# Attention: seven of a group's 48 maximum pieces placed behind the two projections of the second half; the later stages' turns as loops

**Profiler page.** One profiled execution on the slowest core, in us unless ns is written; L12 is line 12 of the kernel. 1 busy time (PEld: TensorE's weight loads), 2 busy tenths in 40 slices (PEclk: granted clock), 3 DMA queues, 4 the chain that ended last, 5 costly groups with the idle time before them and its releaser, 6 DMA issues. The chain is left out here.

```text
span 4677.8 us, 57925 instructions
## 1 busy us (share of the span) xinstructions
PE 3975.8 (85%) x21463; PEld 2576.9 (55%) x21463; DVE 2854.9 (61%) x4125; ACT 2252.7 (48%) x4040; POOL 2062.2 (44%) x1028
## 2 busy tenths in 40 slices
PE   8999999999968999799999189999999996994661
PEld 4444444444427777665666077777777775781220
DVE  2553563554533222246878699999999997583115
ACT  1332332333332222234454299999999997331110
POOL 4330331321101221102222399999999997431230
PEclk8999999999979999899999599999999998996885
DMA  3122211221130101122222322312231212556997
GB/s 117 46 55 64 73 35 57 73 66 41 40 121 25 37 18 37 58 99 89 102 87 93 109 101 73 109 52 94 73 109 48 98 37 74 195 196 215 290 292 238
DMA packets 186774, 448.57 MB, mean 96 GB/s; under 512 B 18209, under 2 KB 19873, under 8 KB 185985
## 3 DMA queue, kind: packets, MB, share of 16 engines
q1 hardware_dynamic: 164016, 376.33, 24.2%
q0 software_dynamic: 18256, 60.19, 4.5%
q10 hardware_dynamic: 4224, 8.39, 0.5%
HBM read 266.31 MB, written 127.94 MB: 84 GB/s over the span
## 5 line engine op out<-in xcount | busy, mean ns | idle before, releaser
L1417 POOL TENSOR_TENSOR sc_hb<-sc_w,sc_b_all 128x2048 f32<-128x2048 f32 x256 | 1157.5, 4556 | 34.0 <-DMA sc_b_all<-bc_d 17.0
L1451 ACT ACTIVATE sc_decay<-sc_dt,sc_a_neg 128x512 f32<-128x512 f32 x1024 | 826.3, 807 | 38.0 <-DVE sc_hb L1556 33.7
L1441 ACT ACTIVATE sc_h_T<-sc_turn,sc_c_col 128x512 f32<-128x512 f32 x1024 | 816.6, 798 | 2.6 <-PE sc_turn L1489 2.0
L1489 PE MATMUL sc_turn<-sc_ident,sc_hb 128*128 128x128 f32 x4096 | 660.0, 284 | 119.0 <-ACT sc_h_T L1441 54.9
L1489 PEld LDWEIGHTS sc_turn<-sc_ident,sc_hb 128*128 128x128 f32 x4096 | 442.0, 141 | 346.8 <-ACT sc_h_T L1441 220.1
L1556 DVE TENSOR_TENSOR_SCAN sc_hb<-sc_decay,sc_hb 128x512 f32<-128x512 f32 x512 | 603.0, 1217 | 12.7 <-POOL sc_hb L1417 6.2
L1556 DVE TENSOR_TENSOR_SCAN sc_hb<-sc_decay,sc_state,sc_hb 128x512 f32<-128x512 f32 x512 | 609.0, 1265 | 0.4 <-issue 0.3
L1495 PE MATMUL sc_y_acc<-sc_ident,sc_h_T 128*128 128x128 f32 x4096 | 598.6, 273 | 0.0
L343 ACT ACTIVATE at_probs<-at_sc_T 128x512 f32<-128x512 f32 (+3 forms) x768 | 328.2, 501 | 349.7 <-PE at_sc_T L431 291.7
L1495 PEld LDWEIGHTS sc_y_acc<-sc_ident,sc_h_T 128*128 128x128 f32 x4096 | 478.4, 141 | 0.1
L518 DVE TENSOR_REDUCE at_part_max<-at_misc 128x1 f32<-128x512 f32 (+3 forms) x512 | 277.4, 585 | 129.0 <-PE at_misc L401 80.0
(11 more groups left out here) (257 smaller groups left out, 6987.2 us busy)
## 6 DMA issues: line engine op xcount, KB each, us to landing
ex_w<-in_w SPq DMA_DIRECT2D x32, 1536.0 KB, 11.3
sc_b_all<-bc_d SPq DMA_DIRECT2D x32, 1024.0 KB, 12.3
ex_w<-in_w SPq DMA_DIRECT2D x32, 768.0 KB, 15.0
at_q_st<-at_high SPq DMA_DIRECT2D x128, 128.0 KB, 3.4
sz_d<-fr_sz SPq DMA_DIRECT2D x64, 256.0 KB, 2.0
xs_d<-fr_xs SPq DMA_DIRECT2D x64, 256.0 KB, 2.0
dt_d<-fr_soft SPq DMA_DIRECT2D x64, 256.0 KB, 2.1
sc_dt<-dt_d SPq DMA_DIRECT2D x16, 1024.0 KB, 5.1
```

The costliest lines, as they stand in the source:

```text
L1417: pool.tensor_tensor(hb[:, n % STATE_SLOTS], w[:, i % 2], b_all[:, i // 2, n].unsqueeze(1).broadcast_to([P, GROUP, CHUNK]), ALU.mult)\
L1441: act.activation(h_T[:, (n * BLOCKS + k) % TURN_SLOTS], turn_b[k % 2][:], ACT.Copy, scale=c_col[:, i // 2, k, n:n + 1]).then_inc(h_T_done, 1)
L1451: act.activation(decay[c % 2][:], dt[:, i % 2, c], ACT.Exp, scale=a_neg[:, i % 2 * GROUP + c, n:n + 1]).then_inc(decay_done, 1)
L1489: last = pe.transpose(turn_b[k % 2][:, c], hb[:, n % STATE_SLOTS, c, k * P:(k + 1) * P], ident[:])
```

**Timings so far.**

| | us |
|---|---|
| Median of 3 runs | 4675.94 (4671.53 to 4683.64) |
| The profiled execution's own time | 4679.54 |
| Its span | 4677.8 |
| PE busy (TensorE products) | 3975.8 (85%) |
| DVE busy (VectorE) | 2854.9 (61%) |
| ACT busy (ScalarE) | 2252.7 (48%) |
| POOL busy (GpSimd) | 2062.2 (44%) |
| Instructions | 57925 |

**Computes.**

```python
x = L0_attn_x                                   # (4, 1024, 512)
x = _layernorm(x + _L0_attn_ref(x, Wq, Wk, Wv, Wo))     # causal attention, 16 heads of 32, RoPE on q and k
x = _layernorm(x + _L0_ffn_ref(x, w1, w2, w3))          # sigmoid(x1) * x2, ternary weights, hidden 1408
x = _layernorm(x + _L1_attn_ref(x, ...))                # convolution, selective scan with 16 states, 1024 channels
x = _layernorm(x + _L1_ffn_ref(x, ...))                 # 64 experts of 192, each token to 8 of them
...
def _L0_attn_ref(x, Wq, Wk, Wv, Wo):
    q, k, v = (proj(Wq), proj(Wk), proj(Wv))
    q = _apply_rope(q, cos, sin)
    k = _apply_rope(k, cos, sin)
    scores = einsum('bhqd,bhkd->bhqk', q, k) / sqrt(dh)
    scores = where(causal, scores, finfo.min)
    probs = softmax(scores, axis=-1)
    attn = einsum('bhqk,bhkd->bhqd', probs, v)
    return einsum('bsi,oi->bso', attn.transpose(0, 2, 1, 3).reshape(B, S, D), Wo)
```

**Patch.** Stage A1 is split in two, A1q and A1k, with a new stage behind each: X0 with three pieces of the next group's maxima behind the query projection, X1 with four behind the key projection. The rounds 4 to 8 have two, two, one, one and one piece fewer. In the feed-forward, front, routing and expert stages, the turns of GpSimd, ScalarE, TensorE and VectorE become loops of the engine, with their counter in a register (17 `Fori` in all; the diff below shows some of them, cut to the changed lines).

```diff
@@ -74,11 +74,13 @@
     STACK_DMAS, STACK_DMAS_POOL = 2 * (PARTS - 1) * HG, 2 * HG
 
 
-    PIECES_IN = [0, 0, 0, 4, 5, 8, 8, 8, 8, 7, 0, 0]
+    PIECES_IN = [0, 0, 0, 4, 3, 6, 7, 7, 7, 7, 0, 0]
+    EXTRA, EXTRA_ROUND = (3, 4), 4
     ROW_ROUND = 10
     HIGH_STEP = 2
     MISC, SC = 3, 3
-    assert sum(PIECES_IN) == len(PIECES) and len(PIECES_IN) == ROUNDS
+    assert sum(PIECES_IN) + sum(EXTRA) == len(PIECES) and len(PIECES_IN) == ROUNDS
+    assert len(STEPS[0]) == EXTRA_ROUND
 
     def round_of(ci, step):
 
@@ -88,8 +90,13 @@
     def pieces_of(ci, step):
 
         r, r0 = round_of(ci, step) % ROUNDS, round_of(ci, 0) % ROUNDS
-        first = sum(PIECES_IN[:r])
-        return [(n, n - sum(PIECES_IN[:r0])) for n in range(first, first + PIECES_IN[r])]
+        first, first_0 = (sum(PIECES_IN[:x]) + (sum(EXTRA) if x >= EXTRA_ROUND else 0) for x in (r, r0))
+        return [(n, n - first_0) for n in range(first, first + PIECES_IN[r])]
+
+    def extra_pieces(part):
+
+        first = sum(PIECES_IN[:EXTRA_ROUND]) + sum(EXTRA[:part])
+        return [(first + k, k) for k in range(EXTRA[part])]
 
     def schedule(last):
 
@@ -101,14 +108,14 @@
         stages, u = [], 0
         order = []
         for g in range(GROUPS):
-            order += [("A0", g + 2), ("C", g * QB), ("A1", g + 2), ("C", g * QB + 1)]
+            order += [("A0", g + 2), ("C", g * QB), ("A1q", g + 2), ("X0", g), ("A1k", g + 2), ("X1", g), ("C", g * QB + 1)]
         for stage, i in order + [("D", 0), ("V", 0)]:
-            if last and (stage[0] == "A" and i >= GROUPS or stage == "V"):
+            if last and (stage[0] == "A" and i >= GROUPS or stage == "V" or stage[0] == "X" and i == GROUPS - 1):
                 continue
             stages.append((stage, i, u))
             if stage == "C" and not (last and i // QB == GROUPS - 1):
                 u += sum(len(pieces_of(i, s)) for s in range(len(STEPS[i % QB]))) + i % QB
-            u += {"V": QT, "A0": 2, "A1": 2, "C": 0, "D": QT}[stage]
+            u += {"V": QT, "A0": 2, "A1q": 1, "A1k": 1, "X0": EXTRA[0], "X1": EXTRA[1], "C": 0, "D": QT}[stage]
         return stages, u
 
     n_uses = schedule(False)[1]
@@ -277,7 +284,7 @@
 
             def turn(b, last):
                 for stage, i, u in schedule(last)[0]:
-                    if stage == "A1":
+                    if stage == "A1k":
                         rotate(b, i)
 
                         pool.wait_ge(pv_done, b * TURN_ROUNDS + (i - 1) * ROUNDS + 2)
@@ -298,12 +305,12 @@
             act.sem_inc(exp_done, HG)
             act.wait_ge(const_made, CONSTANTS)
 
-            def take(b, j, half, u):
+            def take(b, j, half, u, both=range(2)):
 
                 if half == 0 and u != LEAD_A[0]:
 
                     act.wait_ge(low_done, 2 * (b * GROUPS + j))
-                for qk in range(2):
+                for qk in both:
                     act.wait_ge(misc_full, filled(b, u + qk))
                     act.activation(raw[:, qk, half * BANK:(half + 1) * BANK], misc[bank_of(b, u + qk)][:],
                                    ACT.Copy).then_inc(misc_free[bank_of(b, u + qk)], 1)
@@ -327,8 +334,12 @@
 
             def turn(b, last):
                 for stage, i, u in schedule(last)[0]:
-                    if stage[0] == "A":
-                        take(b, i, int(stage[1]), u)
+                    if stage == "A0":
+                        take(b, i, 0, u)
+                    if stage == "A1q":
+                        take(b, i, 1, u, (0,))
+                    if stage == "A1k":
+                        take(b, i, 1, u - 1, (1,))
                     if stage == "V":
                         take_values(b, u)
                     if stage == "C":
@@ -370,9 +381,9 @@
             pe.wait_ge(loaded, 32)
             pe.wait_ge(const_made, CONSTANTS)
 
-            def project(b, j, half, u):
-
-                for qk in range(2):
+            def project(b, j, half, u, both=range(2)):
+
+                for qk in both:
                     pe.wait_ge(misc_free[bank_of(b, u + qk)], emptied(b, u + qk - MISC))
                     for k in range(KD):
                         last = pe.matmul(misc[bank_of(b, u + qk)][:], (w_q, w_k)[qk][:, k, (j % GROUPS) * P:(j % GROUPS + 1) * P],
@@ -469,7 +480,13 @@
                         if stage == "A0" and i == GROUPS:
 
                             pe.wait_ge(x_T_loaded, 16 * (b + 2))
-                        project(b, i, int(stage[1]), u)
+                        if stage == "A0":
+                            project(b, i, 0, u)
+                        else:
+                            project(b, i, 1, u - "qk".index(stage[2]), ("qk".index(stage[2]),))
+                    if stage[0] == "X":
+                        for n, v in extra_pieces(int(stage[1])):
+                            piece(b, i + 1, n, u + v)
                     if stage == "V":
                         values_of(b, u)
                     if stage == "C":
@@ -499,15 +516,15 @@
         @block.vector
         def _(dve):
             dve.sem_inc(block_done, 1)
-            def exchange(b, j, u):
-
-                if u != LEAD_A[0] + 2:
+            def exchange(b, j, us):
+
+                if us[0] != LEAD_A[0] + 2:
 
                     for done, dmas in ((stacked, STACK_DMAS), (stacked_p, STACK_DMAS_POOL)):
                         dve.wait_ge(done[(j - 1) % 2], 16 * dmas * (b * (GROUPS // 2) + (j - 1) // 2 + 1))
-                for qk in range(2):
-
-                    dve.wait_ge(misc_free[bank_of(b, u + qk)], emptied(b, u + qk))
+                for qk, u in enumerate(us):
+
+                    dve.wait_ge(misc_free[bank_of(b, u)], emptied(b, u))
                     dve.sem_inc(passed, 1)
                     dve.stream_shuffle(swap[:, qk, :], raw[:, qk, :], mask=[p ^ 1 for p in range(32)]).then_inc(swapped, 1)
 
@@ -526,8 +543,11 @@
 
             def turn(b, last):
                 for stage, i, u in schedule(last)[0]:
-                    if stage == "A1":
-                        exchange(b, i, u)
+                    if stage == "A1k":
+                        exchange(b, i, (u - 1 - EXTRA[0], u))
+                    if stage[0] == "X":
+                        for n, v in extra_pieces(int(stage[1])):
+                            piece_max(b, n, u + v)
                     if stage == "C":
                         g, qb = divmod(i, QB)
                         if not (last and g == GROUPS - 1):
@@ -656,7 +676,7 @@
-            for pair in range(0, CHUNKS // 2):
+            with pool.Fori(0, CHUNKS // 2) as pair:
...
@@ -708,7 +728,7 @@
-            for pair in range(0, CHUNKS // 2 - 1):
+            with act.Fori(0, CHUNKS // 2 - 1) as pair:
...
@@ -776,7 +796,7 @@
-            for pair in range(0, CHUNKS // 2 - 1):
+            with pe.Fori(0, CHUNKS // 2 - 1) as pair:
...
@@ -849,7 +869,7 @@
-            for pair in range(0, CHUNKS // 2 - 1):
+            with dve.Fori(0, CHUNKS // 2 - 1) as pair:
...
@@ -1017,7 +1037,7 @@
-            for b in range(0, B - 1):
+            with pool.Fori(0, B - 1) as b:
...
@@ -1191,7 +1211,7 @@
-            for b in range(1, B):
+            with pe.Fori(1, B) as b:
...
@@ -1795,7 +1815,7 @@
-            for b in range(1, B - 1):
+            with act.Fori(1, B - 1) as b:
...
@@ -2097,7 +2117,7 @@
-            for q in range(1, PAIRS // TURN - 1):
+            with pool.Fori(1, PAIRS // TURN - 1) as q:
...
@@ -2109,7 +2129,7 @@
-            for q in range(0, PAIRS // TURN):
+            with pe.Fori(0, PAIRS // TURN) as q:
...
@@ -2213,7 +2233,7 @@
-            for q in range(1, PAIRS // TURN):
+            with dve.Fori(1, PAIRS // TURN) as q:
...
```

More of the change, by code:

```diff
@@ L208, in turn @@
                 for stage, i, u in schedule(last)[0]:
-                    if stage == "A1" and i == GROUPS - 1 and not last:
-                        sp.wait_ge(misc_full, filled(b, u + 1))
+                    if stage == "A1k" and i == GROUPS - 1 and not last:
+                        sp.wait_ge(misc_full, filled(b, u))
                         load_x_T(b + 1)
@@ L560, in _ @@
             for j in range(2):
-                exchange(0, j, LEAD_A[j] + 2)
+                exchange(0, j, (LEAD_A[j] + 2, LEAD_A[j] + 3))
             for n in range(len(PIECES)):
@@ L1122, in _ @@
             turn(0, first=True)
-            for b in range(1, B):
+            with act.Fori(1, B) as b:
                 turn(b)
@@ L1268, in _ @@
             turn(0, first=True)
-            for b in range(1, B):
+            with dve.Fori(1, B) as b:
                 turn(b)
@@ L2039, in _ @@
             act.wait_ge(const_made, 4)
-            for q in range(0, PAIRS // TURN):
+            with act.Fori(0, PAIRS // TURN) as q:
                 for s in range(TURN):
```

**Effect.** Slower: a run takes 1.2% more time than it did.

The changed kernel takes 4725.24 us (median of 4, 4717.83 to 4731.19) against 4674.05 us of the kernel before: a ratio of 1.0115, 95% interval 1.010 to 1.013. It is 51 us slower. The profiled execution has a span of 4720.7 us, with a mean granted clock of 0.924 (0.932 before).

The account below looks back on a forecast made before the run. The prediction took TensorE to bound attention, its eight-piece rounds held by three PSUM banks that VectorE must empty. It summed 4676 + 8 (attention) + 7 (loops) = 4691 us, range 4655 to 4735.

Parts of the forecast that it names:

- the sign: Whole kernel: slower, at a chance of 0.45, against faster 0.27 and within 0.3% 0.28.
- the place: Attention, around the two projections: the added time lies where TensorE, which hardly records a wait, has no room.
- the range: Whole kernel: a time of 4655 to 4735 us, around the forecast of 4691 us.
- the net of a group: Attention: delay less what rounds and rotated keys give back, +0.5 us a group, +8 us in all.
- What the rounds give back: Attention's eight-piece rounds: seven pieces leaving, at 0.70 us each, return 4.9 us at most; 3.2 us taken.
- The delay behind the projections: Attention: the later block's first scores come at about 468.4 instead of 463.39, 5.0 us later.
- The wait for rotated keys hidden: Attention's later block: rotated keys are ready, for which ScalarE waits 3.22 us; 1.3 us taken as returned.
- rival of the prediction: Eight-piece rounds wholly bound by the bank ring, loops free: -1.2 us a group, 4658 us; chance of faster 0.27.
- the loops: Later stages: about 17 TensorE loop passes, with jumps and waits worked out in registers, cost +7 us.
- The sum: Whole kernel: 4676 + 8 for attention's groups + 7 for the loops = 4691 us.

**Why the sign, the place and the range were right, and why the net of a group was not.**

**The main cause.** The change makes TensorE wait for PSUM banks around the projections, and behind the longest of these waits, 1.26 us, the granted clock falls to 0.50 for about 7 us in each of the 14 groups that project and find maxima. With that one wait taken away, by shuffling the key behind the maxima, and all seven pieces left in place, the kernel took 1.0036 of the time before, not 1.0115: 33 of the 51 us came back, and the clock fell in 1 group of 14. With three pieces behind the key in place of four, it took 1.0024, and 42 us came back. With a wait of 2.17 us behind the key projection and no piece moved, it took 1.0061, and the clock fell in all 14 groups.

**What the rounds give back: a term mis-sized.** The prediction divided a round of 5.6 us by its eight pieces, took the 0.70 us as the ceiling, and counted 3.2 us for the seven pieces that leave. With the clock undisturbed (the kernel whose key shuffle stands last), the rounds 4, 5, 7 and 8 lost 0.60, 0.83, 0.36 and 0.23 us for 2, 2, 1 and 1 pieces, together 2.02 us for six, 0.34 us a piece: 2.4 us for seven. A round's length divided by its pieces isn't the price of a piece; the scores and the sums are in it as well. In the changed kernel itself less is seen, since round 4 grows by 1.3 us at the low clock.

**The delay behind the projections: right.** Forecast 5.0 us from VectorE's reciprocal, the second shuffle and the banks' order; measured 5.53 (the later block's first scores begin 12.05 us behind the start of the query projection, where they began at 6.52). The chain was read rightly off the list of VectorE's stages, the four extra pieces and their order included.

**The wait for rotated keys hidden: right in kind.** 1.3 us were forecast. Round 6 went from 6.92 to 5.05 us in the changed kernel and to 5.63 with the clock undisturbed; some 0.3 us of that are the piece that left, so the wait itself gave back about 1.5 and 1.0 us.

**The step that failed: nothing in the sum for the clock.** The sum treated a wait as the time it lasts. Net +0.5 us a group was forecast; the medians give +3.8 (44.92 to 48.71). What the same group would take at the full clock can be estimated from the rounds: first scores at 12.05 us, round 6 at 5.05 and the rounds 9 to 11 at 9.04 us as in the changed kernel, and the rounds 4, 5, 7 and 8 at 4.96, 4.58, 5.51 and 5.36 us as in the kernel whose key shuffle stands last. That is 46.6 us, or +1.6: the forecast was 0.5 us short in the delay and 0.8 us too generous for the pieces, and 0.2 us too careful for the keys. The other 2.2 us a group are the low clock, the largest part of the miss. With the 1.26 us wait gone as well, the group took 45.65 us, +0.7.

What the low clock costs by itself is seen where two pieces stand behind each projection. There every group has the same code and a wait of 1.60 us for the exponentials; groups took 45.3 us where the clock stayed at 1.00, 48.3 where it was 0.50 for about 6.8 us, and 51.5 where it was for 13.6. In the trace of before it could be seen too: 27 us at the low clock, with two rounds of 7.9 and 10.8 us where others have 6.9 and 5.9. The prediction didn't use it.

**Luck.** The sign rests on the delay, which was read rightly, and holds without the clock (+1.6 or +0.7 us a group). That the time lay inside the range, 10 us from its upper end, is luck in part: no term or rival of the prediction led above 4691 us, and what led there was the term left out. The 7 us allowed for the loops, which cost nothing, made up for some of it.

The Trainium skill, in "TensorE: Matmul & The Clock Gate", section "A second HAM failure mode: psum-queue depth-cycling", tells of a kernel that cycles through PSUM banks and whose small idle times between groups of matmuls make the clock swing between its two levels. The traces here agree: the waits are for one of three banks in turn, and the granted clock swings between 1.00 and 0.50 in every such group. The Trainium skill adds there that what suffers is the throughput, by the price of each fall and return; here that price is read from the rounds, 6.84 us for round 4 against 4.96 at the full clock. Waits that are not for a bank did the same here: the clock fell behind those for the exponentials (1.60 us) and for the shuffle (2.17 us).

**The loops: no cost.** +7 us were allowed for about 17 loop passes of TensorE, with no row to price a jump. The loops alone measured 0.9996 of the time before (0.9985 to 1.0007), that is somewhere between 7 us less and 3 us more, and TensorE was busy 96.9 of 100 us in the same stretch of the feed-forward stage with and without them. The prediction said that the loops remove instructions; that is so of the program's text, but the executed ones rose from 57925 to 60042.

**The sum, 14 or 15 groups.** The mean stretch of a group grew from 45.8 to 49.0 us; 14 such groups are 44 us. The fifteenth, in the last batch, finds maxima but projects nothing: there the pieces stand right behind the block, and TensorE waits 4.1 us for the reciprocal and the product of VectorE. The granted clock falls behind this wait too, and stays at 0.50 for about 10 us. This group is about 7 us longer in the changed kernel, and 5 to 7 us in each variant with extra pieces. Together these are some 51 us, against 52 us between the two traces at the end of attention. The prediction had given this group the same price as the others. Its total of 4691 us was 34 us short of 4725.

**What to carry to other kernels.**

Before work is moved into a gap ahead of a full TensorE, list what stands in the queue of the engine that must empty the banks: a reciprocal of 3.35 us or a shuffle of 1.3 us ahead of a maximum becomes a wait of TensorE as soon as its products ask again for a bank whose maximum hasn't been taken. With three banks, three pieces and the next projection did so here, two pieces and the projection did not. Price such a wait by itself and by what the granted clock does behind it, from a stretch of the same trace where it fell; here the second, about 2.2 us a group, was larger than the wait of 1.26 us itself. And to see what a piece costs in a round, compare rounds with more and fewer pieces, don't divide a round by its pieces.

**What the runs showed of the hardware that I had not expected.**

- Short waits are enough. The granted clock fell to 0.50 in all 14 groups with a wait of 1.26 us behind smaller ones of 0.32, 0.70 and 0.21 us; without the 1.26 us it fell in 1 of 14 with the key's shuffle last and in 2 of 14 with three pieces behind the key, and with a lone wait of 1.60 us two rounds later in 12 of 14. With the same waits, group for group, it sometimes fell and sometimes not, so from the waits alone it wasn't foretold for one group, only counted over many.
- The same attention code had 27 us at the clock of 0.50 in one profiled execution and none in another. A difference of some microseconds between two traces can be this alone.
- Loops with waits worked out in registers, on four engines in four stages, cost nothing that could be measured, though 2117 more instructions were executed.
- A slow clock hides in the busy column: the busy time of TensorE rose by 32 us with the same products, and in the windows at 0.50 it read 2.00 of 2.00.

Left open: whether the remaining 0.7 us a group, the waits of 0.70 and 0.32 us, and the 4.1 us of the fifteenth group can be removed together, which would tell whether moving pieces gains anything at all. It wasn't tried.
